# Two of 25 gathered slots of a GNN's last phase picked by TensorE from a table in SBUF

### Which function is being tuned?

```python
h = x @ Wn.T + bn                      # 12500 x 64
h_src = h[src]                         # 400000 x 64, the gather
w = ssp(edge_feats @ We1.T + be1)      # ssp(z) = softplus(z) - log 2
w = ssp(w @ We2.T + be2)
m = h_src * w
agg = segment_sum(m, dst, V)
out = ssp(agg @ Wc.T + bc) @ Wp.T + bp
x = layernorm(x + out)
```

### Which lines change?

In `e3` GpSimd now issues 23 gathers per block. The other two slots are picked from `hn_split`, which holds every row of `h` in SBUF as two parts, the upper bits and the rest. For each of the two slots ScalarE makes seven 128x128 one-hot matrices from a row of keys (`low_hots`, a block ahead, one buffer per slot); TensorE does 28 products of 128x448 into two banks (`pick`); VectorE masks 896 values per partition by the high digit and sums them in 14s (`take`). `x1` goes to HBM after the layer norm and is loaded again for the end; `x` is loaded late, too; `s1` shares `lg1`'s place. The stage ahead of `e3` also writes `hn_split`, and the setup also makes the keys.

```diff
+GSEL = 2
+GLOW = 7
+GHIGH = NQ // GLOW
+GHALF = GHIGH // 2
+assert GLOW * GHIGH == NQ and GHALF * F <= 512
...
+        x1_table = nc.dram_tensor("x1_table", (VN, F), F32).ap()
+        gate_dram = nc.dram_tensor("gate_dram", (NB, GSEL * P), F16).ap()
...
+                dve.tensor_single_scalar(gate_i[:, :, :], sel_a_i[:, SEL - GSEL:, :], 147, ALU.mult)
+                dve.drain()
+                dve.tensor_single_scalar(gate_i[:, :, :], gate_i[:, :, :], 10, ALU.arith_shift_right)
+                dve.drain()
+                dve.tensor_copy(gate_hi[:, :, :].rearrange("p n j -> p j n"), gate_i[:, :, :])
+                dve.drain()
+                dve.scalar_tensor_tensor(gate_low[:, :, :], gate_hi[:, :, :].rearrange("p n j -> p j n"), -float(GLOW),
+                                         sel_q[:, SEL - GSEL:, :], ALU.mult, ALU.add)
+                dve.drain()
+                dve.scalar_tensor_tensor(gate_low[:, :, :], gate_low[:, :, :], float(P), sel_digit[0][:, SEL - GSEL:, :],
+                                         ALU.mult, ALU.add)
...
-            wide = tiles.enter_context(nc.sbuf_tensor(f"{tag}_wide", [P, 6, XE], F32))
+            wide = tiles.enter_context(nc.sbuf_tensor(f"{tag}_wide", [P, 5, XE], F32))
             xT_e = [wide[:, u, :] for u in range(2)]
-            lg1, s1, gate_e, lg2 = (wide[:, k, :] for k in range(2, 6))
+            lg1, gate_e, lg2 = (wide[:, k, :] for k in range(2, 5))
+            s1 = lg1
...
+            took = SLOTS - GSEL
+            key_in = [tiles.enter_context(nc.sbuf_tensor(f"{tag}_key_in{u}", [P, GSEL * P], F16)) for u in range(2)]
+            low_hot = [tiles.enter_context(nc.sbuf_tensor(f"{tag}_low_hot{s}", [P, GLOW, P], F32R)) for s in range(GSEL)]
+            high = tiles.enter_context(nc.sbuf_tensor(f"{tag}_high", [P, GSEL, GHIGH], F32))
+            masked = tiles.enter_context(nc.sbuf_tensor(f"{tag}_masked", [P, F, GHIGH], F32))
...
+                    def keys(n, u):
+                        sp.dma_start(key_in[u][:, :], gate_dram[bass.ds(n, 1), :].to_broadcast([P, GSEL * P])
+                                     ).then_inc(keys_in[u], 16)
+
+                    def keys_ahead(n, u):
+                        sp.wait_ge(low_made, GSEL * n + GSEL)
+                        keys(n + 2, u)
...
-                        for j in range(SLOTS):
+                        for j in range(took):
...
+                    def pick(n, s):
+                        pe.wait_ge(low_made, GSEL * n + s + 1)
+                        pe.wait_ge(pick_taken, GSEL * n + s + 1)
+                        for h in range(GLOW):
+                            for part in range(2):
+                                for c in range(2):
+                                    last = pe.matmul(bank[c][:, 0:GHALF * F], low_hot[s][:, h, :],
+                                                     hn_split[:, c * GHALF * GLOW + h:(c + 1) * GHALF * GLOW:GLOW,
+                                                              part * F:(part + 1) * F],
+                                                     start=(h == 0 and part == 0), stop=(h == GLOW - 1 and part == 1))
+                        last.then_inc(pick_psum, 1)
...
                     def body(n, g, u):
+                        pick(n + 1, 0)
                         second_layer(n + 1)
+                        pick(n + 1, 1)
                         if not isinstance(n, int) or n + 2 < NB:
                             first_layer(n + 2, turn_of(g, u) + 1, u % 2)
                         add_up(n, g, u)
...
+                    def low_hots(n, s, turn, u):
+                        hot = low_hot[s][:, :, :]
+                        if s == 0:
+                            act.wait_ge(keys_in[u], 16 * turn)
+                            act.sem_inc(waited, 1)
+                        if not isinstance(n, int) or n > 0:
+                            act.wait_ge(pick_psum, GSEL * n + s + 1 - GSEL)
+                        for h in range(GLOW):
+                            act.activation(hot[:, h, :], key_in[u][:, s * P:(s + 1) * P], ACT.Abs,
+                                           bias=node_off[:, h:h + 1])
+                        act.drain()
+                        act.activation(hot, hot, ACT.Relu, bias=1.0, scale=-1.0).then_inc(low_made, 1)
+
+                    def body(n, g, u):
+                        more = not isinstance(n, int) or n + 2 < NB
+                        if more:
+                            low_hots(n + 2, 0, turn_of(g, u) + 1, u % 2)
+                        second_logs(n + 1)
+                        if more:
+                            first_logs(n + 2)
+                            low_hots(n + 2, 1, turn_of(g, u) + 1, u % 2)
...
+                    def take(n, s, u):
+                        if s == 0:
+                            dve.tensor_tensor(high[:, :, :],
+                                              gate_hi[:, bass.ds(n, 1), :].rearrange("p o j -> p (o j)").unsqueeze(2)
+                                              .to_broadcast([P, GSEL, GHIGH]),
+                                              iota_row[:, 0:GHIGH].unsqueeze(1).to_broadcast([P, GSEL, GHIGH]),
+                                              ALU.is_equal)
+                        found = banks[:, 0:1024].rearrange("p (c w) -> p c w", w=512)[:, :, 0:GHALF * F].rearrange(
+                            "p c (a f) -> p f c a", f=F)
+                        mine = high[:, s, :].rearrange("p (c a) -> p c a", c=2).unsqueeze(1).to_broadcast(
+                            [P, F, 2, GHALF])
+                        dve.drain()
+                        dve.wait_ge(pick_psum, GSEL * n + s + 1)
+                        dve.tensor_tensor(masked[:, :, :].rearrange("p f (c a) -> p f c a", c=2), found, mine,
+                                          ALU.mult).then_inc(pick_taken, 1)
+                        dve.drain()
+                        dve.tensor_reduce(buf[u][:, took + s, :], masked[:, :, :], AX.X, ALU.add)
...
-                        dve.wait_ge(gathered[u], 16 * SLOTS * (g + 1))
+                        dve.wait_ge(gathered[u], 16 * took * (g + 1))
...
                         make_hot(0, n, 0, since + 1)
+                        if values_ahead:
+                            take(n + 1, 1, (u + 1) % 2)
...
                     def body(n, g, u):
                         more = not isinstance(n, int) or n + 2 < NB
+                        take(n + 1, 0, (u + 1) % 2)
                         add_up(n, g, u)
...
+        hn_split = hn_held.enter_context(nc.sbuf_tensor("hn_split", [P, NQ, 2 * F], F32R))
...
+                    if g >= 2:
+                        dve.wait_ge(f_hi, g - 1)
+                    t = top_i[g % 2][:, 0:b - a, :]
+                    dve.drain()
+                    dve.tensor_single_scalar(t, hn_o[g % 2][:, 0:b - a, :].bitcast(I32), TOP12,
+                                             ALU.bitwise_and).then_inc(f_top, 1)
+                    dve.drain()
+                    dve.tensor_tensor(hn_split[:, a:b, F:2 * F], hn_o[g % 2][:, 0:b - a, :], t.bitcast(F32), ALU.subtract)
...
+                    if g >= 3:
+                        a, b = group(g - 3)
+                        act.wait_ge(f_top, g - 2)
+                        act.copy(hn_split[:, a:b, 0:F], top_i[(g - 3) % 2][:, 0:b - a, :].bitcast(F32)).then_inc(f_hi, 1)
...
+                for k in range(4):
+                    a, b = PCUT[k], PCUT[k + 1]
+                    sp.dma_start(x1[:, a:b, :], x_v[:, a:b, :]).then_inc(a_x_in[k], 16)
...
+                    sp.wait_ge(f_xb, g + 1)
+                    sp.dma_start(x1_v[:, a:b, :], x1[:, a:b, :]).then_inc(x_store, 16)
...
+                for k in range(4):
+                    a, b = PCUT[k], PCUT[k + 1]
+                    sp.dma_start(x1[:, a:b, :], x1_v[:, a:b, :]).then_inc(a_x_in[k], 16)
```

More of the change, by code:

```diff
@@ L48 @@
 CQ = 7
+PCUT = (0, 14, 42, 70, NQ)
 NPACK = NQ // CQ
@@ L100, in gnn_kernel @@
         x_v, out_v, p1_v, h1_v, hn_v = nodes(x), nodes(out), nodes(p1_table), nodes(h1_table), nodes(hn_table)
+        x1_v = nodes(x1_table)
         ident = sb("ident", [P, P])
@@ L161, in gnn_kernel @@
                 .rearrange("p (j w) -> p j w", w=WIN) for h, (a, b) in enumerate(HALVES)]
-        node_off_i = sb("node_off_i", [P, HI2], I32)
-        node_off = sb("node_off", [P, HI2])
+        node_off_i = sb("node_off_i", [P, GLOW], I32)
+        node_off = sb("node_off", [P, GLOW])
+        gate_hi = sb("gate_hi", [P, NB, GSEL])
         hi_key = sb("hi_key", [P, 1])
-        others = sb("others", [P, HI1, H], F32R)
         others_f = hot[0][:, :, :].rearrange("p j w -> p (j w)")[:, 0:PICK].rearrange("p (a f) -> p a f", f=H)
-        picked = sb("picked", [P, SEL, H])
-        rest = sb("rest", [P, SEL, H])
         acc = sb("acc", [F, ACC])
-        x1 = sb("x1", [P, NQ, F])
-        root = sb("root", [P, NQ, H])
-        h1_deg = sb("h1_deg", [P, NQ, H + 1])
         h1_degT = sb("h1_degT", [CQ * (H + 1), NPACK * P])
```

(108 more changed lines are left out.)

### What did one profiled run look like?

The page is one execution under the profiler, slowest core; times in us unless marked ns, Lnnn a source line. Parts: engine busy times, 40 slices in busy tenths (PEclk is TensorE's granted clock), DMA queues, the critical chain, the costliest instruction groups (busy, mean ns, idle before and its releaser), DMA issues. The chain is left out here.

```text
span 9690.0 us, 147348 instructions
## 1 busy us (share of the span) xinstructions
PE 7374.5 (76%) x45123; PEld 6762.7 (70%) x45124; DVE 5759.0 (59%) x6867; ACT 4850.6 (50%) x8146; POOL 6802.9 (70%) x6954
## 2 busy tenths in 40 slices
PE   6999999888889999998888754444444445666665
PEld 6999999888889999998888633333333334555554
DVE  4666676777656666676677544444444444555555
ACT  3666666555546666665555243434343433333343
POOL 4777777765537777777666377777777777777774
PEclk9999999999989999999999777777777777888887
DMA  3111121111111122221111122222222222222221
GB/s 76 47 48 49 49 49 46 42 39 38 38 32 49 49 49 48 47 49 40 38 38 38 33 52 51 53 50 54 50 54 50 54 50 54 50 54 50 54 50 36
DMA packets 391376, 459.65 MB, mean 47 GB/s; under 512 B 196464, under 2 KB 258631, under 8 KB 390804
## 3 DMA queue, kind: packets, MB, share of 16 engines
q0 software_dynamic: 220000, 164.28, 10.1%
q1 hardware_dynamic: 169378, 294.14, 9.6%
q10 hardware_dynamic: 1938, 0.49, 0.0%
HBM read 448.12 MB, written 10.27 MB: 47 GB/s over the span
## 5 line engine op out<-in xcount | busy, mean ns | idle before, releaser
L610 PE MATMUL banks<-split_sb,e_low_hot 128*128 128x400 f32 x20000 | 4280.6, 358 | 39.5 <-ACT e_low_hot L580 39.5
L610 PEld LDWEIGHTS banks<-split_sb,e_low_hot 128*128 128x128 f32 x20000 | 3793.6, 192 | 85.1 <-ACT e_low_hot L580 40.0
L808 POOL DMA_INDIRECT big<-hn_table,src_i x3125 | 3099.5, 992 | 958.5 <-issue 947.9
L555 POOL DMA_INDIRECT big<-p_table,src_i x1875 | 1805.5, 963 | 753.2 <-issue 559.7
L555 POOL DMA_INDIRECT big<-h_table,src_i x1875 | 1807.1, 964 | 730.5 <-issue 556.6
L580 ACT ACTIVATE e_low_hot<-e_key_off 128x1536 fp32r<-128x1536 f16 x1000 | 1272.2, 1272 | 1852.1 <-PE banks L613 1821.0
L576 ACT ACTIVATE e_key_off<-e_key_in,node_off 128x384 f16<-128x384 f16 (+1 forms) x4000 | 1920.8, 551 | 113.8 <-DMA e_hi_in<-sel_dram 32.2
L682 DVE SCALAR_TENSOR_TENSOR hot<-dst_f,win_base,banks 128x1536 bf16<-128x1536 f32 (+1 forms) x934 | 1762.6, 1896 | 305.5 <-issue 187.1
L662 DVE TENSOR_REDUCE picked<-banks 128x48 f32<-128x1200 f32 x1000 | 1195.1, 1195 | 1206.8 <-PE banks L613 1204.1
L826 PE MATMUL banks<-e_wide,we 128*128 128x512 f32 x1000 | 630.9, 800 | 1442.3 <-DVE e_wide L922 1432.7
L826 PEld LDWEIGHTS banks<-e_wide,we 128*128 128x128 f32 x1000 | 287.9, 303 | 1723.9 <-DVE e_wide L922 1512.0
(11 more groups left out here) (187 smaller groups left out, 3837.6 us busy)
## 6 DMA issues: line engine op xcount, KB each, us to landing
e_wide<-in_edge_t SPq DMA_DIRECT2D x125, 832.0 KB, 4.5
e_key_in<-sel_dram SPq DMA_DIRECT2D x250, 320.0 KB
e_hi_in<-sel_dram SPq DMA_DIRECT2D x250, 320.0 KB
big<-hn_table,src_i POOLq DMA_INDIRECT x3125
big<-p_table,src_i POOLq DMA_INDIRECT x1875
big<-h_table,src_i POOLq DMA_INDIRECT x1875
src_i<-in_src SPq DMA_DIRECT2D x375, 12.5 KB, 1.7
x<-in_x SPq DMA_DIRECT2D x1, 3136.0 KB, 11.0
```

Source lines behind the costliest of these rows:

```text
L555: pool.indirect_dma_start(buf[u][:, j, 0:ROW0], None, table, bass.IndirectOffsetOnAxis(ap=src_i[u][:, j:j + 1], axis=0),).then_inc(gathere ...
L610: pe.matmul(o, low_hot[gr][:, h, e], split_sb[:, h:HI1 * HI2:HI2, part * H:(part + 1) * H], start=(h == 0 and part == 0), stop=False)
L808: pool.indirect_dma_start(buf[u][:, j, 0:F], None, table, bass.IndirectOffsetOnAxis(ap=src_i[u][:, j:j + 1], axis=0),).then_inc(gathered[u ...
```

### How fast was the old version?

| | |
|---|---|
| time, median of 3 runs | 9696.16 us (9692.97 to 9697.18) |
| profiled execution, time / span | 9691.73 us / 9690.0 us |
| busy share of the span: TensorE, VectorE, ScalarE, GpSimd | 76%, 59%, 50%, 70% |
| gathers of the last phase (L808) | 3125, busy 3099.5 us, idle before them 958.5 us |
| additions of the last phase (L848) | 8550 records, 50 per visit, so 171 visits in 125 blocks |
| TensorE picks of the first two phases (L610) | 20000 records, busy 4280.6 us |
| granted clock, 6700 to 8000 us / 8000 to 9400 us | 0.73 / 0.81 |

### What did the forecast say?

GpSimd's gathers were to bound the first 80 blocks of the last phase (190 us gained) and TensorE the last 45 (45 us); less some 30 us around, about 200 us gained, giving 9500 us, range 9420 to 9640.

### What happened to the run time?

Run time went down by 3.1%.

The changed kernel takes 9394.2 us (9389.86 to 9397.43, 4 runs) against 9694.56 us (9692.36 to 9697.18) for the kernel before in the same runs: a ratio of 0.969, 95% interval 0.9673 to 0.9707, about 300 us less.

What follows compares the result with a forecast made beforehand.

Steps and rivals of the forecast that it cites:

- GpSimd sets the pace, 1.297 us per gather: Last phase: 1774 gathers at 1.297 us each set the pace, 32.4 us for a block of 25.
- The sum: The prediction's reckoning for the last phase: GpSimd's gathers against added work on other engines, about 200 us gained.
- The first 80 blocks follow GpSimd and gain about 2.4 us each, 190 us: Last phase, one-visit blocks: TensorE needs 26 to 28 us, beneath GpSimd's 29.9 us, so 190 us gained.
- With two visits TensorE needs 31 to 33 us, so the last 45 blocks become bound by it and gain about 1 us each, 45 us: Last phase, two-visit blocks: TensorE at 31 to 33 us becomes the limit; 45 us gained over 45 blocks.
- TensorE's term: TensorE per block: picks 12 to 13 us, layers 5.30 and 4.80 (less when busier), 5.67 per visit; two visits 31 to 33.
- the 12 to 13 us forecast for both: TensorE's 56 products of 448 columns per block in the last phase, at 0.21 to 0.24 us each.
- Some 30 us in the stages around, for the split table, the late load of x and the keys: Stages around the last phase: some 30 us of added cost, set against the gain.
- The strongest way to slower is the lower clock in the picks: Last phase: 56 picks cost about 22 us, a block 36 to 43 us, time near 10,400 us; slower overall had chance 0.12.
- The forecast terms, 190 + 45 - 30: Gains of 190 us in the first 80 blocks and 45 in the last 45, less 30 in the stages around.

### Why was the prediction right in direction and too small?

The main cause of the gain is that GpSimd issues 250 fewer gathers, two in each of 125 blocks, and sets the pace of the last phase in both kernels. From the first gather's start to the last one's are 4050.7 us before and 3729.8 us after, 1.297 and 1.298 us per gather. With the 23 gathers kept and the picks left out the kernel took 9391.7 us, as with them (9394.2); with the picks kept and all 25 gathers issued it took 9708.86 us, 19.6 us over the kernel before. The gain goes with the gathers alone. No run tested whether the transfers themselves, and not GpSimd's issue, set that pace; the traces speak against it: the DMA engines are 21% to 24% busy in the last phase of both kernels, and the gathers of the second phase, with rows half as long (64 bf16 values against 64 f32), have the same median length of 0.955 us.

A block makes one visit, 50 products for one window of nodes, up to about block 80, and two after it. The layers are the two products of the edges' gate; a pick is 28 products with the split table for one slot.

- **GpSimd sets the pace, 1.297 us per gather: right.** The sum held that nothing else ends GpSimd's waits; of its 540.7 us idle from 7000 to 9300 us, 3.7 were behind TensorE, which changes nothing. Its gathers follow one another in both kernels with next to no wait for another engine (4.3 us behind TensorE in the whole phase before, 7.6 us after). The Trainium skill, "Perfetto Trace Analysis", section "GPSIMD Engine Instruction", advises to time GpSimd's instructions by start-to-start spacing and not by their recorded length. This trace agrees: the recorded median is 0.955 us, the spacing 1.297 us, and only the latter gives the time.
- **The first 80 blocks follow GpSimd and gain about 2.4 us each, 190 us: right, a little low.** They gained 205 us, 2.6 each, close to two gathers at 1.297 us.
- **With two visits TensorE needs 31 to 33 us, so the last 45 blocks become bound by it and gain about 1 us each, 45 us: wrong, and the main miss.** The rule was sound, the slower of the two engines sets the pace, but TensorE's term was mis-sized, and so the wrong engine was named. It was summed from the layers' lengths before, 5.30 and 4.80 us, read in a one-visit block where TensorE idled for 14 and 3 us ahead of them, and took off only some 2 us for their getting shorter, where 4 us came. After, with next to no pause, the clock of the two-visit stretch is 1.00 instead of 0.82, the layers take 2.96 and 3.06 us (both together 6.1 us, where the two-visit blocks before had 9.7), and the two picks 5.9 us each, just under the 12 to 13 us forecast for both. With 11.4 us for two visits the records' lengths add up to 29.2 us; they overlap a little, some 1 us of short pauses comes in, and the trace shows 29.64 us from block to block. That is just under the 29.8 us of 23 gathers, so GpSimd still sets the pace (771 gathers in 1000 us of these blocks, and 771 with the picks left out, too), and these blocks gain the full 2.6 us each, 116 us in all. By these rows the shorter layers are what lets the picks fit: with 9.7 us for the layers the block would need about 33 us (29.64 + 9.7 - 6.1), an estimate that no run tried.
- **The margin was tested.** With the products of one picked slot doubled, 5.7 us more per block, the kernel took 9638.92 us, 245 us more, or 5.4 us for each of 45 blocks. GpSimd then waited 5.6 us behind TensorE in each two-visit block, and kept its 1.297 us per gather in the one-visit blocks. So a two-visit block fits with nearly nothing to spare.
- **Some 30 us in the stages around, for the split table, the late load of x and the keys: right in kind, 19 us in size.** The gathers of the last phase start 18.7 us later. The setup, with the keys, accounts for 3.0 us (the first gather of the whole kernel starts at 135.6 us, before at 132.6). The stage that also writes the split table takes 17.5 us more: from the second phase's last gather to the last phase's first are 219.0 us, before 201.5. VectorE's two added operations are busy for 15.7 and 6.3 us there; which part of the stage costs the time was not tried alone. The two phases between give 1.8 us back. After the last gather, where x is loaded late, nothing was lost (105.0 us, before 104.7).
- **The strongest way to slower is the lower clock in the picks: it did not come.** The picks themselves keep TensorE busy, and the granted clock rose to 0.91 and 1.00. The Trainium skill, "TensorE: Matmul & The Clock Gate", section "What's actually happening", says that the default state is throttled and that activity releases the throttle. The trace agrees: without the picks nearly the same stretches show 0.74 and 0.86. What the picks cost at the lower clock was not tried.

The forecast terms, 190 + 45 - 30, are 205 us. Measured in the traces they are 205 + 116 - 19 = 302 us: 71 of the 97 us missed lie in the two-visit blocks, 15 in the others and 11 in the stages around.

### What carries over to other kernels?

Where one engine's issue sets the pace, count its instructions times their start-to-start spacing; work moved to engines that wait for it is free until their own sum per block reaches that pace. Size that sum at the clock that the busier engine will have: the two layers that were read after pauses took 5.3 and 4.8 us, and in a stream without pauses 3.0 and 3.1 us. Do the sum for the heaviest kind of block on its own, since there the margin goes first (here from about 6 us to nearly nothing with the second visit).

### What was not expected of the hardware?

- More work on TensorE made its other work shorter: in the two-visit blocks the two layers went from 9.7 to 6.1 us, with the granted clock going from 0.82 to 1.00.
- GpSimd's issue didn't notice the others: VectorE's busy time in 1000 us rose from 556.50 to 755.98 us and ScalarE's from 388.82 to 624.02 us, and the gathers issued were 772 and 771.
- The gathers' count fell and their spacing didn't: 250 of them left out were worth 320.9 us against the kernel before, 1.28 us each, at a spacing of 1.297 us before and 1.298 after.
